# An expert stage with its dimensions cut 128+64 and the remainders in halves of TensorE's array, in a five-stage fp32 kernel

## The edit

- The model dimension of 192 is contracted as 128 + 64, no longer as 96 + 96. The normalised tokens lie in `xa` (the first 128) and `xb` (the last 64, twice, in both halves of the partitions). The two remainders of 64, gate's and up's, are two matmuls in the upper and the lower 64 rows of the array, on different PSUM banks.
- Hidden units have 128 rows throughout, 18 in a tile, two to a round; a unit may hold two experts, and `pick` spreads the gates by row. The two spreads of a round are matmuls on 9 rows each, at rows 0 and 32.
- The down product has 128 output columns from a full matmul and 64 from a matmul in one half of the array's columns, so that the partial sums of even and odd units lie in two halves of a PSUM bank and are added at the end of a tile (four additions instead of one).
- The norm centres by a matmul with I - 1/D, and runs with the router as one pipeline over the tiles, with the logits kept in PSUM; the copy of x on GpSimd is gone.
- All loops of the stage are written out.

```diff
@@ -1062,27 +1062,37 @@
-    E, EH = 8, 192
+
+    E = 8
     G = E + 1
     TW = 94
     NT = N // TW
-    SC = FF // 128
-    NU = E * KD + SC
+    NTILE = N // PAIR
+    HT = (E * D + FF) // 128
+    NPR = HT // 2
+    HI = 64
+    GW = 32 + G
+    HOME = [4, 5, 7, 6, 4]
...
-        x = s.sb("x", [P, KD, N])
-        xb = s.sb("xb", [P, KD, PAIR])
...
-        wg = s.sb("wg", [P, KD, E * EH])
-        wu = s.sb("wu", [P, KD, E * EH])
-        wd = s.sb("wd", [P, E * KD, D])
-        wsg = s.sb("wsg", [P, KD, FF])
-        wsu = s.sb("wsu", [P, KD, FF])
-        wsd = s.sb("wsd", [128, SC, D])
...
+        cm = s.sb("cm", [P, KD, 256])
+        sums = s.sb("sums", [128, 128])
+        wra = s.sb("wra", [128, G])
+        wrb = s.sb("wrb", [HI, G])
         sgb = s.sb("sgb", [TW, 1])
         rank = s.sb("rank", [TW, E])
-        pick = s.sb("pick", [G, G * 128])
-        lg = s.sb("lg", [TW, NT, G])
+        pick = s.sb("pick", [GW, NPR * 128])
+        wg = s.sb("wg", [128, HT * 128])
+        wu = s.sb("wu", [128, HT * 128])
+        wb = s.sb("wb", [128, HT * 128])
+        wda = s.sb("wda", [128, HT, 128])
+        wdb = s.sb("wdb", [128, HT, HI])
+        xa = s.sb("xa", [128, N])
+        xb = s.sb("xb", [128, N])
+        sqa = s.sb("sqa", [128, 2, PAIR])
+        sqb = s.sb("sqb", [HI, 2, PAIR])
+        rstd = s.sb("rstd", [128, 2, PAIR])
+        eps = s.sb("eps", [128, 1])
...
-        gates = s.sb("gates", [TW, NT, G])
-        gT = s.sb("gT", [G, N])
+        gates = s.sb("gates", [TW, NT, GW])
+        gT = s.sb("gT", [GW, N])
         sg = s.sb("sg", [128, 2, PAIR])
-        gu = s.sb("gu", [128, 2, PAIR])
-        hid = s.sb("hid", [128, 2, PAIR])
-        ln = NormAll(s, "ln", PS, C.ones, C.eps5, lambda i: x[:, :, ds(i * PAIR, PAIR)])
...
-            pe.wait_ge(small, NS)
-            ln.pe(nc, pe, lambda k, i: h[:, k, ds(i * PAIR, PAIR)])
...
-                nc.tensor.sem_inc(gate_asked, 1)
-                for t in range(3):
+            pe.wait_ge(first, 32)
+
+            def center(i):
+                if i >= 2:
+                    pe.wait_ge(x_ready, i - 1)
+                for o in range(2):
                     for k in range(KD):
-                        mm = nc.tensor.matmul(PS[0:TW, 4, t * G:(t + 1) * G], xb[:, k, t * TW:(t + 1) * TW],
-                                              wr[:, k, :], start=k == 0, stop=k == KD - 1)
+                        mm = nc.tensor.matmul(PS[:, i % 2 * 2 + o, 0:PAIR], cm[:, k, o * 128:(o + 1) * 128],
+                                              h[:, k, cols(i)], start=k == 0, stop=k == KD - 1)
+                mm.then_inc(centered, 1)
+
+            def var(i):
+                pe.wait_ge(squared, i + 1)
+                if i >= 2:
+                    pe.wait_ge(logvar, i - 1)
+                nc.tensor.matmul(PS[:, 4 + i % 2, 0:PAIR], sums[0:HI, :], sqb[:, i % 2, :], start=True, stop=False)
+                nc.tensor.matmul(PS[:, 4 + i % 2, 0:PAIR], sums[:, :], sqa[:, i % 2, :], start=False, stop=True)\
+                    .then_inc(varred, 1)
+
+            def router(i):
+                if i == 0:
+                    pe.wait_ge(small, NS)
+                pe.wait_ge(x_ready, i + 1)
+                for t in range(3 * i, 3 * i + 3):
+                    nc.tensor.matmul(PS[0:TW, 6, t * G:(t + 1) * G], xb[0:HI, t * TW:(t + 1) * TW], wrb[:, :],
+                                     start=True, stop=False)
+                    mm = nc.tensor.matmul(PS[0:TW, 6, t * G:(t + 1) * G], xa[:, t * TW:(t + 1) * TW], wra[:, :],
+                                          start=False, stop=True)
                 mm.then_inc(routed, 1)
-            pe.wait_ge(gates_ready, 1)
-            for t in range(NT):
-                mm = nc.tensor.transpose(PS[0:G, t // 5, gcols[t]], gates[:, t, :], C.ident[0:TW, 0:TW])
-            mm.then_inc(turned, 1)
-            pe.wait_ge(gT_ready, 1)
+
+            for i in range(NTILE + 2):
+                if i < NTILE:
+                    center(i)
+                if 1 <= i <= NTILE:
+                    var(i - 1)
+                if i >= 2:
+                    router(i - 2)
+
+            def gate_up(H):
+                i, u, b = H // HT, H % HT, H % 2 * 2
+                w = slice(u * 128, (u + 1) * 128)
+                if H >= 2:
+                    pe.wait_ge(gu_ready, H - 1)
+                nc.tensor.matmul(PS[:, b, 0:PAIR], wb[0:HI, w], xb[0:HI, cols(i)], start=True, stop=False)
+                nc.tensor.matmul(PS[:, b + 1, 0:PAIR], wb[HI:128, w], xb[HI:128, cols(i)], start=True, stop=False)
+                nc.tensor.matmul(PS[:, b, 0:PAIR], wg[:, w], xa[:, cols(i)], start=False, stop=True)\
+                    .then_inc(gate_summed, 1)
+                nc.tensor.matmul(PS[:, b + 1, 0:PAIR], wu[:, w], xa[:, cols(i)], start=False, stop=True)\
+                    .then_inc(up_summed, 1)
+
+            def turn_gates():
+                pe.wait_ge(gates_ready, 1)
+                for a, bank in enumerate(HOME):
+                    if a == 4:
+                        pe.wait_ge(gT_ready, 1)
+                    for t in range(5 * a, min(5 * a + 5, NT)):
+                        mm = nc.tensor.transpose(PS[0:GW, bank, t % 5 * TW:(t % 5 + 1) * TW], gates[:, t, :],
+                                                 C.ident[0:TW, 0:TW])
+                    mm.then_inc(turned, 1)
+                pe.wait_ge(gT_ready, len(HOME))
+
+            def spread(R):
+                i, w = R // NPR, slice(R % NPR * 128, (R % NPR + 1) * 128)
+                if R:
+                    pe.wait_ge(hid_ready, 2 * R)
+                nc.tensor.matmul(PS[:, 4, 0:PAIR], pick[0:G, w], gT[0:G, cols(i)], start=True, stop=True)\
+                    .then_inc(gb_even, 1)
+                nc.tensor.matmul(PS[:, 5, 0:PAIR], pick[32:GW, w], gT[32:GW, cols(i)], start=True, stop=True)\
+                    .then_inc(gb_odd, 1)
+
+            def down(R):
+                i, r = R // NPR, R % NPR
+                if r == 0 and i:
+                    pe.wait_ge(h_ready, i)
+                pe.wait_ge(hid_ready, 2 * R + 2)
+                for o in range(2):
+                    nc.tensor.matmul(PS[HI * o:HI * (o + 1), 7, 0:PAIR], wdb[:, 2 * r + o, :],
+                                     hid[:, (2 * R + o) % 4, :], start=r == 0, stop=r == NPR - 1)
+                for o in range(2):
+                    mm = nc.tensor.matmul(PS[:, 6, 0:PAIR], wda[:, 2 * r + o, :], hid[:, (2 * R + o) % 4, :],
+                                          start=r == 0 and o == 0, stop=r == NPR - 1 and o == 1)
+                mm.then_inc(down_done, 1)
+
             pe.wait_ge(loaded, NBIG)
-            pe.wait_ge(kept, NPAIR + 1)
-            with pe.Fori(0, NPAIR) as i:
...
-                down(NU - 1)
-
+            for R in range(NTILE * NPR):
+                gate_up(2 * R)
+                gate_up(2 * R + 1)
+                if R == 0:
+                    turn_gates()
+                spread(R)
+                if R:
+                    down(R - 1)
+            down(NTILE * NPR - 1)
 
         @block.scalar
         def _(act):
-            ln.act(nc, act)
-            with act.Fori(0, NPAIR) as i:
-                act.wait_ge(routed, i + 1)
-                nc.scalar.activation(lg[:, ds(i * 3, 3), :], PS[0:TW, 4, 0:3 * G].rearrange("p (t g) -> p t g", g=G),
-                                     ACT.Copy).then_inc(logits, 1)
+            act.wait_ge(blank, 1)
+
+            def square(i):
+                act.wait_ge(centered, i + 1)
+                nc.scalar.activation(sqa[:, i % 2, :], PS[:, i % 2 * 2, 0:PAIR], ACT.Square)
+                nc.scalar.activation(sqb[:, i % 2, :], PS[0:HI, i % 2 * 2 + 1, 0:PAIR], ACT.Square)\
+                    .then_inc(squared, 1)
+
+            def root(i):
+                act.wait_ge(varred, i + 1)
+                if i >= 2:
+                    act.wait_ge(x_ready, i - 1)
+                nc.scalar.activation(rstd[:, i % 2, :], PS[:, 4 + i % 2, 0:PAIR], ACT.Ln, bias=eps[:, 0:1])\
+                    .then_inc(logvar, 1)
+                act.wait_ge(logvar, i + 1)
+                nc.scalar.activation(rstd[:, i % 2, :], rstd[:, i % 2, :], ACT.Exp, scale=-0.5).then_inc(rstd_ready, 1)
+
+            def silu(H):
+                act.wait_ge(gate_summed, H + 1)
+                if H >= 2:
+                    act.wait_ge(gu_ready, H - 1)
+                nc.scalar.activation(sg[:, H % 2, :], PS[:, H % 2 * 2, 0:PAIR], ACT.Silu).then_inc(silu_ready, 1)
+
+            for i in range(NTILE + 1):
+                if i < NTILE:
+                    square(i)
+                if i:
+                    root(i - 1)
...
+            silu(0)
+            silu(1)
+            for a, bank in enumerate(HOME):
+                act.wait_ge(turned, a + 1)
+                at = slice(5 * a * TW, min(5 * a + 5, NT) * TW)
+                nc.scalar.activation(gT[:, at], PS[0:GW, bank, 0:at.stop - at.start], ACT.Copy).then_inc(gT_ready, 1)
```

(180 more changed lines are left out.)

## What the kernel has to compute

```python
h = h + _L0_ffn_ref(_layernorm(h, axis=-1), ...)

def _L0_ffn_ref(x, router_w, w_gate, w_up, w_down, ws_gate, ws_up, ws_down, sg_w, sg_b):
    # D = 192, E = 8 experts with H = 192, one shared expert with HS = 768
    probs = jax.nn.softmax(x @ router_w, axis=-1)
    gates, idx = jax.lax.top_k(probs, TOPK_ROUTED)            # 2
    gates = gates / jnp.sum(gates, axis=-1, keepdims=True)
    dense_g = jnp.sum(jax.nn.one_hot(idx, n_exp, dtype=x.dtype) * gates[..., None], axis=-2)
    g = jax.nn.silu(jnp.einsum('bsd,edh->bseh', x, w_gate))
    u = jnp.einsum('bsd,edh->bseh', x, w_up)
    expert_out = jnp.einsum('bseh,ehd->bsed', g * u, w_down)
    routed = jnp.einsum('bse,bsed->bsd', dense_g, expert_out)
    shared = jax.nn.silu(x @ ws_gate) * (x @ ws_up) @ ws_down
    alpha = jax.nn.sigmoid(x @ sg_w + sg_b)
    return alpha * shared + (1.0 - alpha) * routed
```

## The kernel as it stood

| | |
|---|---|
| median of 3 runs | 4202.18 us (4192.22 to 4228.98) |
| profiled execution | 4191.77 us, span 4190.1 us |
| PE busy | 3559.5 us, 85% |
| PE weight loads busy | 2629.8 us, 63% |
| DVE busy | 2389.1 us, 57% |
| ACT busy | 1614.8 us, 39% |
| POOL busy | 1524.0 us, 36% |
| mean granted TensorE clock | 0.901 of full speed |
| expert stage: first matmul, loop's first matmul, end of last addition to h | 2217.59, 2287.19, 2854.10 us |

### Its profile

One profiled execution on the slowest core, in us unless ns is written; L12 is line 12 of the kernel. 1 busy time (PEld: TensorE's weight loads), 2 busy tenths in 40 slices (PEclk: granted clock), 3 DMA queues, 4 the chain that ended last, 5 costly groups with the idle time before them and its releaser, 6 DMA issues. The chain is left out here.

```text
span 4190.1 us, 61136 instructions
## 1 busy us (share of the span) xinstructions
PE 3559.5 (85%) x21849; PEld 2629.8 (63%) x21849; DVE 2389.1 (57%) x2731; ACT 1614.8 (39%) x3666; POOL 1524.0 (36%) x1036
## 2 busy tenths in 40 slices
PE   5757789989999999999975999997999999975494
PEld 1444466766666666666653666664777777753493
DVE  0232299999999999999973222222354555534001
ACT  2111366666666666666641111111233333322120
POOL 0000066666666666676640000001233333310303
PEclk8667899999999999999996999997799999976797
DMA  2000122232223222332212000000222222210593
GB/s 70 0 0 0 65 90 89 89 103 92 89 89 103 92 89 89 103 105 94 93 67 51 0 0 0 0 0 21 86 72 76 84 74 73 84 44 32 165 260 100
DMA packets 119480, 296.69 MB, mean 71 GB/s; under 512 B 22643, under 2 KB 72339, under 8 KB 118748
## 3 DMA queue, kind: packets, MB, share of 16 engines
q1 hardware_dynamic: 110716, 287.84, 20.9%
q0 software_dynamic: 8640, 7.14, 0.7%
HBM read 277.78 MB, written 17.03 MB: 70 GB/s over the span
## 5 line engine op out<-in xcount | busy, mean ns | idle before, releaser
L917 POOL TENSOR_TENSOR ssm_hc<-ssm_hs,ssm_cb 128x1128 f32<-128x1128 f32 x384 | 989.8, 2578 | 491.6 <-DVE ssm_hs L983 478.0
L983 DVE TENSOR_TENSOR_SCAN ssm_hs<-ssm_da,PS 128x1128 f32<-128x1128 f32 x384 | 958.8, 2497 | 18.1 <-ACT ssm_da L837 1.2
L694 PE MATMUL PS<-ssm_hc,all_identity 128*128 128x282 f32 x3088 | 837.8, 420 | 69.1 <-DVE ssm_gt L988 56.2
L694 PEld LDWEIGHTS PS<-ssm_hc,all_identity 128*128 128x128 f32 x3088 | 595.3, 197 | 266.4 <-DVE ssm_gt L988 63.8
L837 ACT ACTIVATE ssm_da<-ssm_dt,ssm_vc 128x282 f32<-128x282 f32 x1544 | 682.2, 518 | 101.1 <-DVE ssm_hs L983 100.5
L975 DVE TENSOR_TENSOR PS<-PS,ssm_bb 128x1128 f32<-128x1128 f32 x385 | 506.1, 1315 | 0.0
L1752 POOL TENSOR_TENSOR att_wvt<-att_tilt,att_v 128x512 f32<-128x512 f32 x192 | 202.3, 1054 | 503.5 <-PE PS L1549 500.8
L1545 PE MATMUL PS<-att_eT,att_wvt 128*128 128x141 f32 x1536 | 288.7, 311 | 0.0
L1276 DVE TENSOR_TENSOR moe_gu<-moe_sg,PS 96x282 f32<-96x282 f32 (+1 forms) x176 | 78.5, 446 | 368.6 <-ACT moe_sg L1203 368.6
L1203 ACT ACTIVATE moe_sg<-PS 96x282 f32<-96x282 f32 (+1 forms) x176 | 70.9, 403 | 482.8 <-PE PS L1172 482.8
L1545 PEld LDWEIGHTS PS<-att_eT,att_wvt 128*128 128x128 f32 x1536 | 212.6, 193 | 51.2 <-issue 19.4
(11 more groups left out here) (353 smaller groups left out, 5638.3 us busy)
## 6 DMA issues: line engine op xcount, KB each, us to landing
ssm_cb<-ssm_rows SPq DMA_DIRECT2D x132, 564.0 KB, 7.3
ssm_bb<-ssm_rows SPq DMA_DIRECT2D x132, 564.0 KB, 3.6
att_rb<-att_rows SPq DMA_DIRECT2D x256, 211.5 KB
sw_wi<-in_sw_wi SPq DMA_DIRECT2D x36, 576.0 KB, 5.4
sw_wo<-in_sw_wo SPq DMA_DIRECT2D x36, 576.0 KB, 6.6
sw_slots<-sw_zero SPq DMA_DIRECT2D x54, 96.0 KB, 1.8
sw_xt<-sw_slots SPq DMA_DIRECT2D x37, 96.0 KB, 3.8
sw_slots<-sw_yt POOLq DMA_DIRECT2D x36, 96.0 KB, 4.2
```

What stands on the lines that cost most here:

```text
L694: mm = nc.tensor.matmul(y, C.ident[:, :], hc[u % RB][:, i * PAIR:(i + 1) * PAIR], start=q == 0 and i == 0, stop=q == UC - 1 and i == SQ - 1)
L917: nc.gpsimd.tensor_tensor(hc[u % RB][:, :], hs[u % RB][:, :], cb[p][:, SQ * q:SQ * q + SQ, :].rearrange("p a t -> p (a t)"), ALU.mult).the ...
L983: nc.vector.tensor_tensor_scan(out=hs[u % RB][:, :], data0=da[u % RB][:, :], data1=dbx[u % 2], initial=0.0, op0=ALU.mult, op1=ALU.add).the ...
```

## Timing with the edit

Change in run time: -3.2%.

The changed kernel takes 4072.24 us (median), before 4199.24 us beside it; the ratio is 0.9682 (95% interval 0.9631 to 0.9732). Some executions are slow, at a lower mean granted clock, as one of the changed kernel's four was (4365.74 us at 0.826, the others 4066 to 4076 us at 0.893 to 0.894 of full speed), and the ratios leave them out. The profiled execution took 4076.16 us with a span of 4074.2 us, 115.9 us less than the span before.

What follows compares the result with a forecast made beforehand. TensorE was taken to bound the expert loop; 124 us saved there plus 8 us in norm, router and gates, about 132 us, from runs near the lower end of before, gave 4065 us, 8 times in 10 between 3995 and 4135 us.

Steps and rivals of the forecast that it cites:

- TensorE would stay the bound: Expert stage's main loop: TensorE remains the bound, since VectorE and ScalarE have slack and their work per round stays small.
- pairs overlap and each change of the array's form: Expert loop: 20 slots (4.75 us) plus 1.4 us for seven changes, a round 6.15 us, the loop 443 us, 124 us less.
- The price: Expert loop: each change of the array's form costs about 0.2 us, as read from the attention stage at 141 columns.
- norm, router and gates would get 8 us shorter: Before the expert loop, 69.6 us: the straight pipeline overlaps the norm's sweeps and router's serial loop, saving 8 us.
- The sum: Whole kernel: 124 us from the loop and 8 us from norm, router and gates, about 132 us saved, giving 4065 us.
- its large term: Expert stage's main loop: from 567 us to 443 us, 124 us less.
- The way to a slower kernel: Expert loop: no pair overlap, changes at 0.4 us; round 9.45 us, loop 680 us, kernel near 4305 us; slower by over 1%: 0.03.

## Afterwards

### Why the prediction was right, and where it was not

The prediction was 4065 us, between 3995 and 4135 us; the kernel took 4072 us, against 4199 us before.

*Main cause.* The kernel is faster because TensorE, which bounds the expert stage's loop, needs fewer time slots for the same products; a slot is the 0.2375 us of a pass over 282 columns at full clock. The loop went from 566.9 to 440.6 us. A token tile has 252 passes where it had 282 (57 us in eight tiles, from hidden units of 128 rows throughout), and paired half matmuls share slots, so that a round of two hidden units needs 20 slots for 28 passes (137 us in 72 rounds, by the count). For the pairs of gate and up this was tested: with both remainders in the same half of the array, and the same matmuls in the same order, a round took 7.04 us instead of 6.10 us, 68 us in 72 rounds, and the kernel 4177.62 us, 0.996 of the kernel before (0.9914 to 1.0006). For the spread of the gates and the column halves of the down product the same is read from their steps (0.67 and 0.63 us for four passes) and was not tested apart; nor were the 57 us.

*That TensorE would stay the bound:* right. From the loop's second round on it was busy all the time (270 of 270 us between 2330 and 2600 us); VectorE, with four products a round, was busy 84 of these 270 us and left it no wait.

*That pairs overlap and each change of the array's form (from full matmuls to those of one half of the rows or columns, and back) costs about 0.2 us, so that a round takes 6.15 us and the loop 443 us:* right, 6.10 us and 440.6 us (two of the units' gate and up ran ahead of the loop's first spread). The price was taken from the attention stage, at 141 columns and with 13 rows, and it held at 282 columns and 64 rows. With the two pairs of a round side by side, two changes fewer, the round fell to 5.70 us and the loop by 29.2 us, 0.20 us for each. So of the 194 us of slots that the loop saves (57 and 137) the seven changes of a round give a part back: 6.10 us less 20 slots is 1.35 us, 97 us in the loop. The loop before was not free of this either: 566.9 us less its 8 x 282 passes leaves 31 us for the changes at its gate spreads, the ends of its tiles and a start at half clock. That leaves 128 us by the count, where 126 us were measured. The Trainium skill's page "TensorEngine Tiling (Array Packing)", "Key Properties", says that a change of tiling mode drains TensorE. The trace agrees that a change has a price, 0.20 us; the draining itself stands in no row.

*That norm, router and gates would get 8 us shorter:* wrong, this is the step that failed. First matmul to first gate spread went from 69.6 to 80.6 us, 11 us longer, and the norm and router alone from 53.2 to 65.9 us. I counted the overlap of the sweeps, expected a chain through three engines to set the pace, and gave TensorE's own work there no term. But the new centring has eight passes a tile where the mean had four, and with the waits gone TensorE's own work is the step of a tile: 5.41 us at 2.4 GHz, where it still waits 0.33 us for VectorE, but 8.92 us at 1.2 GHz, which it was granted through most of the stretch. Five tiles took 42.5 us; at 5.41 us each it would have been 27 us, and the norm and router about 50 us, 3 us less than before. By this estimate the clock makes up some 15 of the 19 us between the forecast and the result. Nor was this execution a bad one: in three others with the same norm, profiled in the experiments, norm and router took 71.8 to 73.5 us. Before, the same stretch had a clock as low (0.62), which cost less because TensorE waited 30 of the 70 us anyway. With four more matmuls a tile the clock stayed at 2.4 GHz for most of the stretch (0.89 on the mean) and a tile took 6.81 us, in spite of the added work: the loss comes from the clock and not from the chain through three engines. (In totals this run, at 4059 us, is not apart from the changed kernel; the stretch in the trace is.)

*The sum:* it was right by its large term, since the miss of 19 us is small beside the loop's 126 us. That it came within 7 us is partly luck. The terms add up to 132 us saved, the profiles have 116 us and the medians 127 us, while the runs of the kernel before alone lie between 4192 and 4229 us; the sum started from about 4197 us.

*The way to a slower kernel (pairs that don't overlap, changes at 0.4 us):* neither half of it came about.

### What to carry to other kernels

Where matmuls leave half of the array's rows or columns empty and TensorE is the bound, put two of them in the two halves, next to each other in program order, and put pairs of the same form together: the overlap saved 0.47 us a pair here, each change of form cost 0.20 us. Both were read in the trace of the loop; of the 29 us that the order gave there, the kernel's total showed nothing clear of the noise. Before dense float32 loops are counted at full clock, look at what the granted clock is in the stretches of short and narrow matmuls: making a stretch "straight" can move its bound to a TensorE at half speed. In such a stretch, additional matmuls can be cheaper than none: here eight more passes a tile shortened it from 65.7 to 60.8 us.

### What the runs showed of the hardware

A fully busy TensorE is not yet a TensorE at full clock. With the remainders of gate and up both in the same half of the array, it was busy 90.27 of 90.30 us and was granted 1.2 GHz throughout; in another execution of that kernel the clock rose some 27 us after the first spread, and with the pairs in two halves within about 10 us. And in the norm and router of the changed kernel, after pauses of 1.91 and 0.33 us and the first router matmuls of nine columns, the clock fell to 1.2 GHz; it was 0.54 of full speed on the mean of the next 50 us although TensorE was busy 49.66 of them. It stayed at 2.4 GHz through most of the stretch when eight more passes of 282 columns were put into each tile. Which of these things the clock answers to was not parted by the runs.
